# Graph network: an edge sweep over 240 columns of drawn edges instead of 588 columns of all edges

### Which function is being tuned?

```python
_s = jax.random.randint(..., (12500,), 0, 50000, jnp.int32)
_d = jax.random.randint(..., (12500,), 0, 50000, jnp.int32)
_loop = jnp.arange(50000, dtype=jnp.int32)
src = jnp.concatenate([_s, _d, _loop]); dst = jnp.concatenate([_d, _s, _loop])
_o = jnp.argsort(dst, stable=True); src = src[_o]; dst = dst[_o]
...
def _gcn_norm(row, col, n):
    deg = segment_sum(ones, row, n);  dinv = where(deg > 0, deg ** -0.5, 0)
    val = dinv[row]
    cdeg = segment_sum(val, col, n);  cinv = where(cdeg > 0, cdeg ** -0.5, 0)
    return val * cinv[col]
def _gcn_conv(x, W, b, row, col, val, n):
    return segment_sum(val[:, None] * (x @ W)[col], row, n) + b
for W, b in ((W0, b0), (W1, b1), (W2, b2)):       # row = src, col = dst
    x = relu(_gcn_conv(x, W, b, row, col, _gcn_norm(row, col, n), n))
```

### What was edited?

A self edge of a node counts as regular when it is the first that is seen in the order of the edges (a running maximum over `src + 1` of the self edges finds it, along each partition and then over the partitions). Regular self edges are left out of the sweep and put back as a constant 1 in `selfs` and in `deg`. The remaining edges are packed, source and destination, into the bits of one 32-bit float; 30 rounds of `max` (the eight largest of each partition) and `match_replace` (which strikes them out) draw them into a tile of 240 columns (`KC`), and the sweep goes over these. Its ScalarE part and the count of self edges are gone. The overflow flag is also raised when the number of regular edges isn't 50,000 or a partition has more than 240 others; the general path then sums the degrees itself.

```diff
+    KC = 240
...
-                    for t in steps(pool, 0, KE, 4):
+                    for t in steps(pool, 0, KC, 4):
...
-                @block.scalar
-                def _(act):
-                    act.wait_ge(split, 1)
-                    for t in steps(act, 0, KE, 4):
...
-                        nc.scalar.activation(other_hot[:, b, :], tile_hot[:, b, :], ACT.Copy,
-                                             scale=other[:, bass.ds(t.n, 1)]).then_inc(other_hot_made, 1)
...
-                        nc.scalar.activation(self_hot[:, b, :], lane_hot[:, b, :], ACT.Copy,
-                                             scale=own_edge[:, bass.ds(t.n, 1)]).then_inc(self_hot_made, 1)
...
+                    pe.wait_ge(partition_most, 1)
+                    nc.tensor.matmul(ps_small[0:1, :], most_seen[:, KE - 1:KE], ident[:], start=True,
+                                     stop=True).then_inc(most_turned, 1)
+                    pe.wait_ge(before_made, 1)
+                    nc.tensor.matmul(ps_small[:, 0:1], seen_before[:], ones[0:1, 0:1], start=True,
+                                     stop=True).then_inc(carry_turned, 1)
...
-                        pe.wait_ge(other_hot_made, t.n + 1)
-                        add(ps_rank[t.slot(2)], before_h[:], other_hot[:, q, :]).then_inc(ranked, 1)
                         pe.wait_ge(tile_hot_made, t.n + 1)
+                        add(ps_rank[t.slot(2)], before_h[:], hot).then_inc(ranked, 1)
                         pe.wait_ge(lane_hot_made, t.n + 1)
                         add(ps_deg, lane_hot[:, q, :], hot)
-                        pe.wait_ge(self_hot_made, t.n + 1)
-                        add(ps_self, self_hot[:, q, :], hot)
...
-                    for t in steps(pe, 0, KE + 1, 4, end=KE, behind=1):
+                    for t in steps(pe, 0, KC + 1, 4, end=KC, behind=1):
...
+                    ch.mark(V.tensor_copy(src_f[:], src_i[:]))
+                    ch.mark(V.tensor_copy(dst_f[:], dst_i[:]))
+                    ch.link(V.memset(seen_before[:], 0.0))
+                    ch.mark(V.tensor_scalar(edge[:], src_f[:], float(PAD), None, ALU.is_lt))
+                    ch.link(V.tensor_tensor(own_edge[:], src_f[:], dst_f[:], ALU.is_equal))
+                    ch.link(V.tensor_tensor(own_edge[:], own_edge[:], edge[:], ALU.mult))
+                    ch.link(V.scalar_tensor_tensor(node_seen[:], src_f[:], 1.0, own_edge[:], ALU.add, ALU.mult))
+                    V.tensor_tensor_scan(most_seen[:], node_seen[:], node_seen[:], 0.0, ALU.max,
+                                         ALU.max).then_inc(partition_most, 1)
...
+                    ch.mark(V.tensor_reduce(tally[:, 0:1], regular[:], AX.X, ALU.add))
+                    ch.link(V.tensor_tensor(other[:], edge[:], regular[:], ALU.subtract))
+                    ch.mark(V.tensor_reduce(tally[:, 1:2], other[:], AX.X, ALU.add))
...
+                    ch.link(V.tensor_tensor(bits, scratch_i[:], scratch_j[:], ALU.bitwise_or))
+                    ch.mark(V.tensor_tensor(packed[:], packed[:], other[:], ALU.mult))
+                    ch.link(V.tensor_scalar(own_edge[:], other[:], -1.0, -NOTHING, ALU.add, ALU.mult))
+                    ch.link(V.tensor_tensor(packed[:], packed[:], own_edge[:], ALU.add))
+                    for r in range(KC // 8):
+                        top = best[:, 8 * r:8 * r + 8]
+                        ch.link(V.max(top, packed[:]))
+                        ch.link(V.match_replace(packed[:], top, packed[:], NOTHING))
...
-                    for t in steps(dve, -2, KE, 4, end=KE, ahead=2):
+                    dve.wait_ge(split, 1)
+                    for t in steps(dve, -2, KC, 4, end=KC, ahead=2):
                         at(t, 0, ranks)
                         at(t, 2, hots)
                         at(t, 0, slot_keys_of)
...
+                    ch.link(V.tensor_scalar(selfs[:], fb[:], float(N), None, ALU.is_lt))
...
+                    ch.link(V.tensor_tensor(deg[:], deg[:], selfs[:], ALU.add))
```

More of the change, by code:

```diff
@@ L23 @@
 PAD = 1 << 16
+NOTHING = -3e38
 EPS = 1e-5
@@ L156, in gnn_ffn @@
     EFULL, EREST = E // KE, E % KE
+    KC = 240
+    assert N <= 50176 and KC % 8 == 0
     LAYERS = len(gw)
@@ L245, in gnn_ffn @@
         dst_i = sb("dst_i", [P, KE], I32)
-        src_f = sb("src_f", [P, KE])
-        dst_f = sb("dst_f", [P, KE])
-        other = sb("other", [P, KE])
+        clipped_src = sb("clipped_src", [P, KE])
+        edge = sb("edge", [P, KE])
+        deg = sb("deg", [P, NT])
         overflow_i = sb("overflow_i", [P, 1], I32)
@@ L383, in gnn_ffn @@
             slot_keys = [sb(f"slot_keys{i}", [P, NT], c=c) for i in range(2)]
-            deg = sb("deg", [P, NT], c=c)
-            src_tile = sb("src_tile", [P, KE], c=c)
-            src_lane = sb("src_lane", [P, KE], c=c)
+            src_f = sb("src_e", [P, KE], c=c)
+            dst_f = sb("dst_e", [P, KE], c=c)
             own_edge = sb("own_edge", [P, KE], c=c)
-            key1 = sb("key1", [P, KE], c=c)
-            key2 = sb("key2", [P, KE], c=c)
-            scratch_i = sb("scratch_i", [P, KE], I32, c)
-            scratch_f = sb("scratch_f", [P, KE], c=c)
+            node_seen = sb("node_seen", [P, KE], c=c)
+            most_seen = sb("most_seen", [P, KE], c=c)
+            regular = sb("regular", [P, KE], c=c)
+            other = sb("other", [P, KE], c=c)
+            packed = sb("packed", [P, KE], c=c)
+            scratch_i = sb("scratch_i", [P, KE], I32, c)
+            scratch_j = sb("scratch_j", [P, KE], I32, c)
+            seen_row = sb("seen_row", [1, P], c=c)
+            seen_before = sb("seen_before", [1, P], c=c)
+            carry = sb("carry", [P, 1], c=c)
+            tally = sb("tally", [P, 2], c=c)
+            found = sb("found", [P, 2], c=c)
+            totals = sb("totals", [P, 2], c=c)
+            best = sb("best", [P, KC], c=c)
+            real = sb("real", [P, KC], c=c)
+            part_i = sb("part_i", [P, KC], I32, c)
+            part_f = sb("part_f", [P, KC], c=c)
+            src_tile = sb("src_tile", [P, KC], c=c)
+            src_lane = sb("src_lane", [P, KC], c=c)
+            key1 = sb("key1", [P, KC], c=c)
+            key2 = sb("key2", [P, KC], c=c)
             tile_hot = sb("tile_hot", [P, 4, NT], FP16, c)
             lane_hot = sb("lane_hot", [P, 4, P], FP16, c)
-            self_hot = sb("self_hot", [P, 4, P], FP16, c)
-            other_hot = sb("other_hot", [P, 4, NT], FP16, c)
             lane_col = sb("lane_col", [P, 4], c=c)
@@ L402, in gnn_ffn @@
             most = sb("most", [P, 1], c=c)
+            bad = sb("bad", [P, 2], c=c)
             dec = [sb(f"dec{i}", [P, NT], I32, c) for i in range(3)]
@@ L408, in gnn_ffn @@
             ps_deg = ps("ps_deg", [P, NT], c=c)
-            ps_self = ps("ps_self", [P, NT], c=c)
             ps_key = [ps(f"ps_key{i}", [P, NT], c=c) for i in range(2)]
+            ps_small = ps("ps_small", [P, P], c=c)
             cleared = sem("edges_cleared", c)
             edges_in = sem("edges_in", c)
+            partition_most = sem("partition_most", c)
+            most_turned = sem("most_turned", c)
+            before_made = sem("before_made", c)
+            carry_turned = sem("carry_turned", c)
+            tallied = sem("edges_tallied", c)
+            totalled = sem("edges_totalled", c)
             split = sem("edges_split", c)
@@ L499, in finish @@
                         add(ps_key[1], rank_key2[:, b, :], tile_hot[:, q, :]).then_inc(counted, 1)
-                    for t in steps(pe, 0, KE + 1, 4, end=KE, behind=1):
+                    for t in steps(pe, 0, KC + 1, 4, end=KC, behind=1):
                         at(t, 0, count)
                         if t.g is None and t.at == 0:
-                            add(ps_rank[1], ones_h[:], other_hot[:, 0, :])
+                            add(ps_rank[1], ones_h[:], tile_hot[:, 0, :])
                         at(t, -1, finish)
-                    for bank in (*ps_rank, ps_deg, ps_self, *ps_key):
+                    for bank in (*ps_rank, ps_deg, *ps_key):
                         last = nc.tensor.matmul(bank[:], zero_h[:], iota_h[:, :NT], start=False, stop=True,
@@ L510, in _ @@
                     last.then_inc(swept, 1)
+                    pe.wait_ge(tallied, 1)
+                    nc.tensor.matmul(ps_small[:, 0:2], ones[:], totals[:], start=True, stop=True).then_inc(totalled, 1)
                 @block.vector
@@ L516, in _ @@
                     V = nc.vector
-                    def part(to, frm, op0, a, op1=None, b=None):
[L519 to L539, removed]
@@ new lines, in _ @@
+                    V.tensor_tensor_scan(seen_before[:, 1:P], seen_row[:, 0:P - 1], seen_row[:, 0:P - 1], 0.0,
+                                         ALU.max, ALU.max).then_inc(before_made, 1)
+                    dve.wait_ge(carry_turned, 1)
+                    ch.link(V.tensor_copy(carry[:], ps_small[:, 0:1]))
+                    dve.wait_ge(partition_most, 1)
```

(148 more changed lines are left out.)

37 lines of the change are left out of this document (12 added, 25 removed).

### What did one profiled run look like?

One profiled execution on the slowest core, in us unless ns is written; L12 is line 12 of the kernel. 1 busy time (PEld: TensorE's weight loads), 2 busy tenths in 40 slices (PEclk: granted clock), 3 DMA queues, 4 the chain that ended last, 5 costly groups with the idle time before them and its releaser, 6 DMA issues. The chain is left out here.

```text
span 5434.1 us, 147440 instructions
## 1 busy us (share of the span) xinstructions
PE 5116.3 (94%) x29364; PEld 4028.2 (74%) x29364; DVE 4072.6 (75%) x12972; ACT 2994.7 (55%) x11153; POOL 2529.7 (47%) x4455
## 2 busy tenths in 40 slices
PE   5999986777998999989999899999999999799999
PEld 2444442225887888878888688888888888699999
DVE  5999996667774666656666688888888888577777
ACT  2777763334664333333333688888888888233333
POOL 2666657884223666656666444444444444000000
PEclk9999998998999999999999899999999999799999
DMA  0000002224775777767777455555555555388888
GB/s 25 0 0 0 0 0 63 60 60 154 242 242 176 209 207 206 207 179 207 206 208 204 148 175 176 174 174 175 173 175 175 174 174 172 128 284 283 283 283 266
DMA packets 788408, 875.74 MB, mean 161 GB/s; under 512 B 103448, under 2 KB 656177, under 8 KB 788356
## 3 DMA queue, kind: packets, MB, share of 16 engines
q1 hardware_dynamic: 680436, 746.75, 43.3%
q0 software_dynamic: 56304, 77.18, 6.4%
q10 hardware_dynamic: 51616, 51.26, 2.8%
HBM read 592.60 MB, written 358.90 MB: 175 GB/s over the span
## 5 line engine op out<-in xcount | busy, mean ns | idle before, releaser
L1261 POOL DMA_INDIRECT others<-features,row x782 | 789.5, 1010 | 403.8 <-issue 198.8
L1651 ACT ACTIVATE ex<-ps_log,nmx 128x64 f32<-128x64 f32 x3128 | 934.7, 325 | 49.1 <-DVE nmx L1594 1.3
L1346 ACT ACTIVATE hT<-ps_sum,gbT 128x128 f32<-128x128 f32 x1564 | 489.8, 364 | 787.9 <-PE ps_sum L1285 745.2
L1295 PE MATMUL ps_out<-gw_sb,hT 128*128 128x256 f32 x3128 | 805.6, 380 | 0.0
L1525 PE MATMUL ps_tok<-xn,w 128*128 128x257 f32 x3128 | 741.6, 380 | 0.6 <-DVE w L1607 0.6
L1651 ACT ACTIVATION_READ_ACCUMULATOR ex<-ps_log,nmx 128x1 f32 x3128 | 680.3, 217 | 0.0
L1329 DVE TENSOR_SCALAR y<-ps_out,cinv 128x256 f32<-128x256 f32 x782 | 378.0, 483 | 399.9 <-PE ps_out L1295 395.3
L1525 PEld LDWEIGHTS ps_tok<-xn,w 128*128 128x128 f32 x3128 | 593.6, 190 | 84.2 <-DVE w L1607 1.3
L1285 PE MATMUL ps_sum<-pick,others 128*128 128x128 f32 x3128 | 569.7, 277 | 9.6 <-DMA others<-features,row 9.6
L1295 PEld LDWEIGHTS ps_out<-gw_sb,hT 128*128 128x128 f32 x3128 | 535.8, 191 | 40.9 <-issue 0.4
L1474 POOL DMA_INDIRECT others<-features,row x391 | 434.5, 1111 | 177.5 <-POOL row L1191 87.2
(11 more groups left out here) (278 smaller groups left out, 12569.1 us busy)
## 6 DMA issues: line engine op xcount, KB each, us to landing
own<-features SPq DMA_DIRECT2D x1173, 128.0 KB
features<-y SPq DMA_DIRECT2D x782, 128.0 KB
slice_weights<-w SPq DMA_DIRECT2D x391, 256.0 KB, 2.1
o_w<-slice_weights SPq DMA_DIRECT2D x195, 512.0 KB
x_rows<-y SPq DMA_DIRECT2D x391, 128.0 KB, 3.1
xres<-in_x SPq DMA_DIRECT2D x390, 128.0 KB, 2.7
o_x<-x_rows SPq DMA_DIRECT2D x195, 256.0 KB
out<-o_o SPq DMA_DIRECT2D x195, 256.0 KB
```

What stands on the lines that cost most here:

```text
L1261: nc.gpsimd.indirect_dma_start(out=others[b][:], out_offset=None, in_=source[0:NT * P, :], in_offset=bass.IndirectOffsetOnAxis(ap=row[:, r ...
L1295: last = nc.tensor.matmul(ps_out[b], hT[:, q, f * P:(f + 1) * P], k["w"][:, f, :], start=(f == 0), stop=(f == FC - 1))
L1346: last = nc.scalar.activation(hT[:, q, part], ps_sum[q][:, part], ACT.Relu, bias=k["bT"][:, f:f + 1])
L1651: nc.scalar.activation(ex[:, b, part], ps_log[b][:, part], ACT.Exp, bias=nmx[:, b, h:h + 1], accum_out=tot[:, b, h:h + 1]).then_inc(exp_do ...
```

### How fast was the old version?

| | before |
|---|---|
| median of 3 runs | 5434.55 us |
| the profiled execution's own time | 5435.84 us |
| its span in the profile | 5434.1 us |
| mean granted TensorE clock | 0.982 |
| busy TensorE / VectorE / ScalarE / GpSimd, share of the span | 94% / 75% / 55% / 47% |

### Did it help?

Run time went down by 6.9%.

The kernel after takes 5060.49 us (median of 4 runs, 5059.2 to 5064.26) against 5436.11 us (4 runs, 5434.17 to 5439.51): ratio 0.931, 95% interval 0.9293 to 0.9326, 375.6 us less. The forecast was 5068 us.

The account below looks back on a forecast made before the run. The prediction took VectorE, TensorE and GpSimd to bind the sweep together, column by column. From 5434.5 us it took 427 us of sweep and added 60 us of preparation: 5068 us, range 5040 to 5105.

Parts of the forecast that it names:

- The price of a column would stay: Sweep: VectorE's five and GpSimd's two instructions stay, so a column still costs 1.19 us; 240 columns take 286 us.
- the removed time: Sweep: going from 588 columns to 240 gives back 713 - 286 = 427 us, all on the path.
- The draw: Preparation ahead of the sweep: 30 rounds read 588 elements twice, 60 instructions at an estimated 0.77 us, 46 us.
- the preparation as a whole: Ahead of the sweep, on VectorE alone: old about 13 us, new 27 us without rounds; it grows by 60 us.
- Totals and degrees: Totals and added degree steps cost 2 us, about what the removed destination splits give back.
- Later stages would not change: Stages after the sweep and tables: they compute the same from as many slots, so nothing changes there.

### Why was the prediction right, and the steps that missed?

**The main cause.** The kernel fell from 5436.1 to 5060.5 us because the sweep goes over 240 columns instead of 588 at an unchanged price of 1.22 us a column. The sweep fell from 718.4 to 294.2 us, 424.2 us less; the preparation that makes this possible grew by 63.7 us. Nothing of the later work can start during either, so both count in full. Code behind them that was not changed became 16.4 us shorter, which no term of the prediction foresaw.

**The price of a column would stay (right, though one of the bounds named was none).** The prediction said that VectorE, TensorE and GpSimd bind the old column together, took the price of the new one from VectorE's five instructions, and gave nothing for the removed matmul and ScalarE's copies. With all 588 columns back in the new form a column took 1.218 us, against 1.222 us in the old form; with the old form put back on the 240 columns the kernel took 5058.8 us, no more than the 5060.5 us without it. With 48 empty columns and 6 rounds of the draw added, the kernel took 65.4 us more, at 1.226 us a column. So TensorE, busy for all of 400 us in the old sweep, was no bound. In the middle of the new sweep VectorE worked in 237.8 of 240 us and stands in no wait, while GpSimd waits 34.0 of 240 us for TensorE's sums; that GpSimd is no bound is read from this, and no run changed its part. The price itself was set low in both forms: the old sweep was taken as 713 us and took 718.4, the new one as 286 us (1.19 us a column) and took 294.2 (1.226 us). The two misses of 5 and 8 us mostly cancel: the removed time was forecast as 427 us and was 424.2.

**The draw (right in kind, a little small).** The prediction put each of the 60 draw instructions at 0.77 us, the row of a pass over 588 elements with two inputs, 46 us in all. The passes took 0.774 and 0.755 us. But each replacing pass comes with a load of its eight values, 0.09 us, and the instructions of a round follow each other with short gaps, so that a round took 1.68 us and 30 rounds 50.3 us. That is 4.3 us more than forecast; the preparation as a whole was underrated by 3.7 us.

**Totals and degrees (a little small).** The stretch from the end of the sweep to the next loop was to stay as it was, and grew by 2.4 us.

**Later stages would not change (wrong).** What stands behind the sweep and the tables was to take the same time. It became 16.4 us shorter: the first two graph layers took 18.6 us less with their code unchanged, what lies behind them 3.2 us more, and what lies ahead of them 1.0 us less. In the layers VectorE's loop turns (branches back to its start) once in four tiles, and a turn holds up the next tile: ScalarE's interval behind it was 1.71 us before and 1.62 us after in the first layer, where 1.53 us is the median of all. From the loop's branch to VectorE's next instruction it took 280 ns (first layer) and 300 ns (second) before, and 191 ns after; with 94 turns a layer that is 18.6 us. The change lengthens VectorE's program ahead of these loops. With 152 small instructions put into a branch of the old kernel that is never taken, and all executed work as before, a turn took 191 ns, the layers 1259.0 us instead of 1279.7, and the kernel 5413.4 us instead of 5432.9; with 92 it took 5411.3 us. So the position of the loop in VectorE's instruction stream is shown to bring a gain of this size by itself. Neither kernel puts the loops exactly where the changed kernel has them: the 152 count each draw round as two instructions, and the trace has three. The order of the slots isn't needed for the gain (in the old order, with the new code, the layers took 1254.1 us), and the addresses of the tensors in SBUF aren't either (put back to the old ones, the kernel took 5054.7 us). A spread is left open: in the seven kernels with turns of 176 to 191 ns the layers took 1254.1 to 1261.1 us, and the kernels with the same 191 ns still differ by 4.8 us.

So that the forecast of 5068 us lies only 7.6 us from the 5060.5 measured is in part luck: 6 us of added work too little (preparation and tail) and 3 us of removed sweep too much stood against 16 us of gain that no term of the sum held.

### What carries over to other kernels?

When a loop is bound by one engine's instructions, and the trace shows that it hardly waits, price a shorter loop by that engine's distances between starts, and give nothing for work taken off the others, however busy they look. Count whole loops, too: the distances inside one column gave 1.18 us, the whole sweep 1.22 us a column. A compaction pays here because one round of the draw (1.68 us) fills eight columns, while one column of the loop costs 1.22 us: 30 rounds take 50.3 us, and 348 columns less are worth 424 us. When a stage with unchanged code changes its time, look at the loop's turn in the instruction records, before looking at its data, and try instructions that are never executed.

### What did the runs show of the hardware?

- The turn of a VectorE loop is no fixed cost. From the start of the branch to the next instruction the traces have medians of 65 ns before and 62 ns after (sweep), 289 and 79 ns (the loop over the slots behind the sweep), 280 and 300 ns before and 191 ns after (the two graph layers), 280 and 197 ns (last layer). The branch's own record has a median of 56 ns in each of these loops. The Trainium skill, in "Advanced Engine Details and Errata", section "Control Flow Timing", puts a compare-and-branch at about 108 ns; the trace doesn't agree, neither with its 56 ns nor with the 62 to 300 ns to the next instruction, and the measurement decides.
- A changed turn counted in the graph layers, and in two other loops no gain or loss was seen. In the loop over the slots the turn fell by 210 ns in the kernel after, and all between the roots of the degrees and the first gather of the layers took only 1.0 us less; in the last layer the turn rose from 280 to 294 ns with 92 unexecuted instructions, and from its first gather to its last 1590.8 and 1591.1 us passed.
- What in the position decides stays open. The Trainium skill, in "Runtime: NRT & Kernel Launch", section "Instruction fetch mechanics", says that a taken branch out of the fetched pages must wait for a transfer; no run here shows whether that is what differs. The loop of the first projection, which stands ahead of the graph layers, turns in 239 ns in the kernel before, with 152 or 92 unexecuted instructions and in the kernel without the draw, and in 191 ns in the kernel after, with 36 rounds of the draw, with the old column on 240 columns and with the old addresses: it doesn't move together with the turns of the layers, so each loop has to be read by itself.
- In the trace of the kernel after, `max` over 128 x 588 floats took 774 ns, `match_replace` 92 + 755 ns, and a scan over the same 1382 ns.
